# The order of two bias products behind each even quad's lin product

## The diff under test

Behind an even quad's lin product the two bias products change places: the one that opens the next (odd) quad's bank is issued first, together with its wait for `added[q + 1]`, and the one that closes the even quad's bank and signals `lin_done[q]` second.

```diff
                 if q % 2 == 0:
+                    bias(b, q + 1, True)
                     bias(b, q, False).then_inc(lin_done[q], 1)
-                    bias(b, q + 1, True)
                 else:
                     last.then_inc(lin_done[q], 1)
```

## The computation

```python
h = jnp.maximum(_layernorm(x, axis=-1), 0.0)
W = jax.nn.relu(edge_attr @ mlp_w1 + mlp_b1) @ mlp_w2 + mlp_b2
messages = W * h[dst]
agg = jax.ops.segment_sum(messages, src, num_segments=h.shape[0])
x = x + (h + agg) @ lin_w + lin_b
```

## Where the time went without the edit

| | |
|---|---|
| time, median of 3 runs | 747.19 us (747.11 to 748.22) |
| the profiled execution's own time | 746.06 us |
| its span | 744.3 us |
| PE / DVE / ACT / POOL busy in the span | 75% / 76% / 65% / 82% |
| granted TensorE clock in the stretch 60 to 345 us | 1.00 (2.4 GHz) |
| bias product (L453) | x196, 379 ns each by its record |

### Profiler output for the unedited kernel

One profiled execution on the slowest core, in us unless ns is written; L12 is line 12 of the kernel. 1 busy time (PEld: TensorE's weight loads), 2 busy tenths in 40 slices (PEclk: granted clock), 3 DMA queues, 4 the chain that ended last, 5 costly groups with the idle time before them and its releaser, 6 DMA issues.

```text
span 744.3 us, 14420 instructions
## 1 busy us (share of the span) xinstructions
PE 555.5 (75%) x3649; PEld 414.2 (56%) x3649; DVE 565.7 (76%) x2576; ACT 481.2 (65%) x1155; POOL 612.5 (82%) x651
## 2 busy tenths in 40 slices
PE   3999999999999999999999999999998200000000
PEld 2778887887888888888555565555566200000000
DVE  8999999999999999999899999999999200000000
ACT  5898899999999999998677777777776000000000
POOL 4888888888888888888388888888888888888883
PEclk9999999999999999999999999999999555555555
DMA  8799998999999998995466766666676444444432
GB/s 316 258 331 332 343 341 330 350 332 344 338 333 335 346 336 334 349 336 202 130 115 117 127 118 114 114 114 117 116 127 111 51 35 36 35 35 35 35 35 18
DMA packets 79306, 147.39 MB, mean 198 GB/s; under 512 B 9623, under 2 KB 60492, under 8 KB 66990
## 3 DMA queue, kind: packets, MB, share of 16 engines
q1 hardware_dynamic: 44574, 121.26, 46.3%
q0 software_dynamic: 34704, 25.85, 24.9%
HBM read 69.67 MB, written 77.40 MB: 198 GB/s over the span
## 4 chain that ended last, share of the span: by engine, by line
PE 47%; DVE 19%; POOL 18%; issue 10%; DMA 2%; ACT 1%; DVEq 1%; SPq 0%; POOLq 0%
PE ps L462 22%; POOL out_dram L398 18%; PE ps L447 14%; DVE eqs L941 8%; PE ps L453 7%; DVE stat L924 3%; PE ps L543 1%; DVE stat L835 1%; DVE xs L967 1%; PE ps L475 1%; PE ps L527 1%; DMA xs<-x_dram 1%; DMA out_dram<-xdst,sidx 1%; ACT hne L682 1%; DVE chain L798 1%
## 5 line engine op out<-in xcount | busy, mean ns | idle before, releaser
L398 POOL DMA_INDIRECT out_dram<-xdst,sidx x196 | 304.7, 1555 | 70.1 <-issue 54.9
L625 ACT ACTIVATE hn<-xs,chain 128x128 f32<-128x128 f32 x539 | 232.1, 487 | 2.3 <-DVE chain L822 2.3
L363 POOL DMA_INDIRECT xdst<-x_dram,dst_i x196 | 192.0, 979 | 33.1 <-issue 33.1
L462 PE MATMUL ps<-lw_sb,hT 128*128 128x128 f32 x1568 | 212.4, 279 | 0.0
L462 PEld LDWEIGHTS ps<-lw_sb,hT 128*128 128x128 f32 x1568 | 191.1, 192 | 4.2 <-issue 1.2
L835 DVE BATCH_NORM_STATS2 stat<-xs 128x6 f32<-128x128 f32 x776 | 176.9, 274 | 0.0
L830 DVE TENSOR_TENSOR xs<-ps,xs 128x512 f32<-128x512 f32 x196 | 134.1, 684 | 7.5 <-PE ps L453 2.1
L447 PE MATMUL ps<-ident,hn 128*128 128x128 f32 x784 | 126.7, 285 | 12.9 <-ACT hn L625 12.4
L357 POOL TENSOR_SCALAR hn<-xs,chain 128x128 f32<-128x128 f32 x245 | 110.4, 454 | 16.5 <-DVE chain L822 9.0
L447 PEld LDWEIGHTS ps<-ident,hn 128*128 128x128 f32 x784 | 85.3, 142 | 62.9 <-issue 51.8
L941 DVE SCALAR_TENSOR_TENSOR eqs<-ps,srcg,before 128x384 bf16<-128x384 f32 x196 | 117.0, 608 | 0.2 <-issue 0.2
(11 more groups left out here) (106 smaller groups left out, 514.9 us busy)
## 6 DMA issues: line engine op xcount, KB each, us to landing
xs<-x_dram SPq DMA_DIRECT2D x48, 1024.0 KB, 7.3
out_dram<-xs SPq DMA_DIRECT2D x48, 1024.0 KB, 5.2
y_dram<-xdst SPq DMA_DIRECT2D x49, 256.0 KB, 2.6
xs<-attr_t_dram SPq DMA_DIRECT2D x49, 100.0 KB
xdst<-x_dram,dst_i POOLq DMA_INDIRECT x196
out_dram<-xdst,sidx POOLq DMA_INDIRECT x196, 3.3
xs<-x_dram SPq DMA_DIRECT2D x2, 512.0 KB, 4.3
out_dram<-xs SPq DMA_DIRECT2D x4, 256.0 KB
```

Source lines behind the costliest of these rows:

```text
L363: nc.gpsimd.indirect_dma_start(xdst[:, t, :], None, x, bass.IndirectOffsetOnAxis(ap=dst_i[:, t:t + 1], axis=0)).then_inc(gathered_early if ...
L398: nc.gpsimd.indirect_dma_start(out, bass.IndirectOffsetOnAxis(ap=sidx[:, t:t + 1], axis=0), xdst[:, t, :], None, compute_op=ALU.add).then_ ...
L462: last = nc.tensor.matmul(ps[:, QUADS + q, k * P:(k + 1) * P], hT[:, q, k * P:(k + 1) * P], lw_sb[:, :], start=(q % 2 == 0 and k == 0), st ...
L625: last = nc.scalar.activation(hn[:, q, k, :], xs[:, s, t, :], ACT.Identity, bias=chain[:, s, 7, t:t + 1], scale=chain[:, s, 6, t:t + 1])
```

## Measured

Slower: a run takes 1.9% more time than it did.

| | before | after |
|---|---|---|
| time, median of 5 runs | 747.19 us (745.49 to 748.22) | 760.16 us (759.33 to 761.07) |
| span of the profiled execution | 744.3 us | 759.2 us |
| PE / DVE busy in the span | 75% / 76% | 74% / 75% |
| DVE / PE share of the chain of waits | 19% / 47% | 40% / 20% |

The ratio is 1.0187, with a 95% interval of 1.0175 to 1.02. The changed kernel is slower by 13 us, and I had forecast no change.

A forecast was written before the change was run, and what follows sets the result against it. The prediction took TensorE alone to bound the node stage, with its pace unchanged. The terms summed to 0 us, with at most 0.3 us left over from the last batches, giving 747.2 us, within 745.5 to 749.3 us.

The forecast's parts named there:

- The wait for `added`: Node stage, odd quad's bank: the wait must be over 0.27 us earlier, leaving 0.67 us of 0.94, still met before TensorE arrives.
- 3.7 us of slack: Quad 0's closing product to VectorE's add of that bank: `lin_done` 0.27 us later only shrinks the slack to 3.4 us.
- My second claim: End of node stage: only there VectorE waits for closing products; 0.27 us more goes into its 1.42 and 0.61 us idle.
- strongest loss: TensorE's issue: moved wait or signal costs 0.05 us in each of 98 pairs, 4.9 us; slower by over 0.2% had 0.18.

## Review

### Why the prediction was wrong

**What was right.** The change removes and adds no work, and TensorE's pair of bias products keeps its length. The wait for `added`, which moved ahead, shows no cost, as I had said, but the room I gave it was misread: I set VectorE's add of quad 3 (until 302.75 us) against the pair at 303.42 and found 0.67 us. That pair opens quad 1's bank, whose add had run from 298.50 to 299.19 us in the kernel before, so the room was 4.2 us; the claim held with a wrong reading behind it. With the old order of products and only the signal as late as in the new order, the kernel took 761.0 us, as much as the changed kernel's 760.2. So the one thing that acts is that `lin_done` of the even quads comes one product later.

**The step that failed.** I gave the signal of quad 0 3.7 us of slack, by matching the pair of bias products at 299.79 us with VectorE's add of quad 0 at 303.77 us. That pair was quad 2's. Quad 0's is the pair at 303.42 us in the chain of waits; its record begins at 303.35, and VectorE adds the bank 0.42 us later. The slack was nil. The order of the program shows it: the turn in front of quad 0's lin product is quad 2's, the only one that waits for ScalarE in each batch, and VectorE's add behind three statistics steps (303.03 us) is quad 0's. After the change VectorE stood 0.30 us in front of that add, in each batch. My second claim, that only the last batches would see the later signal, fell with it.

**Where the lost time lies.** In the steady part of the node stage a batch grew from 6.97 to 7.28 us, by 0.31 us; times 49 this is the 14.9 us between the spans of the two profiled executions. It has two parts; the large one is read from the traces and tested, the small one is an estimate.

The small part is the later signal's own. With one GpSimd tile fewer, so that GpSimd limits neither order, a batch took 6.89 us with the old order and 7.01 us with the new one, 741.6 and 747.7 us (6.1 us apart, or 8.6 by their ratios to the kernel before, since they ran at different times). The signal comes 0.21 us later (from the record of the pair to the add it is 0.63 us instead of 0.42), and the loop passes on 0.12 of it, since VectorE had some room before its next add (from quad 0's add to quad 1's it is 1.58 us with the new order, 1.70 with the old). In the kernel before, GpSimd's round of 6.97 us was the limit and hid 0.08 of these 0.12. What shows is 0.04 us a batch, some 2 us of the kernel.

The large part, the main cause of the measured loss, is the last step of the variance on VectorE (L798), which stands on the loop, because ScalarE's root waits for it. It takes 16 elements a partition and went from 0.158 to 0.422 us in each batch: 0.26 us, times 49 about 13 us. It is held up by GpSimd, which normalizes quad 3 at that moment. Four readings say so. In the changed kernel quad 3's normalizing starts at 306.14 us and L798 ends at 306.38, where in the kernel before it had ended 0.14 us ahead of that normalizing. The end of the long step goes with GpSimd and not with its own start: 0.24 to 0.30 us behind the start of the normalizing in each batch from 90 to 340 us, also with only the signal made late, where it starts earlier against GpSimd and takes 0.50 us. With nothing changed but this normalizing moved behind the next gather, L798 was back at 0.165 us and the time fell from 760.2 to 751.3 us, while L822, now the step beside that normalizing, went from 0.151 to 0.275 us; with the same move the old order took 749.5 us, so that 13 us between the orders shrank to between 1.8 and 3.5 us. And in the changed kernel with one of quad 3's two tiles taken from GpSimd, L798 was at 0.165 us and the kernel at 747.7 us.

The Trainium skill's page "SBUF — State Buffer", section "Who interferes with whom", says that a VectorE instruction with two SBUF inputs contends with a GpSimd instruction that reads SBUF, and one with at most one SBUF input, outside the two-port modes, does not. The trace agrees for L798, which has two, and for the statistics steps (L835), which have one and took 0.274 us on average before and after. With one of quad 3's two tiles taken from GpSimd it is otherwise: there the normalizing began 0.14 to 0.22 us behind L798's start, much as in the changed kernel (0.14 to 0.17), and L798 was free. The measurement decides there, and why the second tile matters is not shown.

**One pair alone.** With only quad 0's pair swapped the kernel took 747.05 us against 746.15, although VectorE waited 0.29 us for the closing product in each batch. With only quad 2's pair swapped two executions took 748.5 and 748.9 us and two 762.2 and 762.0; only the one of 748.5 was traced, so no run shows that the long ones have the hold. What the later signals do is to bring VectorE's steps into another position against GpSimd's round; where that ends in the hold, the longer batch makes GpSimd wait for the scales (about 0.3 us in each batch), and so ties it to VectorE at the very distance at which the hold recurs. That the rhythm keeps itself up in this way is argued from the timelines. What picks it at the start, and why the hold needs GpSimd's second tile, stays open.

**The range.** The prediction named 752.1 us as its strongest loss, from a cost in TensorE's issue. No run shows such a cost. The range up to 749.3 us was far too narrow for a kernel in which TensorE, VectorE and GpSimd were all nearly full in the stage (from 60 to 345 us of the kernel before, 284.8, 279.3 and 251.4 us busy of 285, GpSimd's gaps between instructions not counted), so that one step's date could upset the others.

### What to carry to other kernels

Before a slack is read off a timeline, tie each record to its loop index by following one batch from signal to reader; equal records repeat, and the wrong neighbour turns a slack of nothing into one of 3.7 us. An engine that shows no idle time in front of a wait may still be released at that very moment: compare the start with the producer's end (here 0.42 us from the record of the pair to the add) before calling the wait met. Where several engines are near full in one loop, the large loss may lie in a short step held up by another engine's work: compare the durations of the same line before and after, not the waits alone, and check by moving that other engine's work.

### What the runs showed of the hardware

A step of 16 elements a partition took anything from 0.16 to 0.53 us by where GpSimd stood. In the changed kernel a batch early in the stage shows the longest, on VectorE's and then GpSimd's timeline:

```profile
51.07 0.53 DVE L798 SCALAR_TENSOR_TENSOR chain<-chain 128x16 f32<-128x16 f32 x1
```

```profile
51.33 0.91 POOL L357 TENSOR_SCALAR hn<-xs,chain 128x128 f32<-128x128 f32 x2
```

The step started 0.26 us ahead of the normalizing and ended 0.27 us behind its start. One batch earlier it started 0.27 us ahead (44.06 and 44.33 us) and took 0.16 us. So a hundredth of a microsecond between two recorded starts lay between no hold and one of over a third of a microsecond.

In the kernel before, too, the step was held in the first batches, there beside a gather. VectorE's and then GpSimd's timeline of the kernel before, early in the stage:

```profile
28.35 0.26 DVE L798 SCALAR_TENSOR_TENSOR chain<-chain 128x16 f32<-128x16 f32 x1
```

```profile
27.77 0.98 POOL L363 DMA_INDIRECT xdst<-x_dram,dst_i  x1 [0.17 <-issue]
28.79 0.45 POOL L357 TENSOR_SCALAR hn<-xs,chain 128x128 f32<-128x128 f32 x1
```

The step ends at 28.61 us, 0.84 us behind the gather's start and ahead of any normalizing. One batch earlier it took 0.35 us, from 21.22 to 21.57, again 0.84 us behind the start of a gather at 20.73. With only quad 2's pair swapped the step's 0.195 us ended at the same 0.84 (0.83 to 0.85). Up to about 85 us a batch took 7.04 us in this kernel, and 6.97 behind that, with L798 at 0.158. So the kernel before has two rhythms of its own; whether this is why its median was 746 us beside some runs and 749 beside others is not shown.

The second thing is that one program, with only quad 2's pair swapped, took 748.5 and 762.2 us in turn at the same clock, so that a median over its four executions, 755.4 us, is a time that none of them took. That the two are steady rhythms of one program is argued, not traced; what a trace shows is the kernel before, with its 7.04 us and then 6.97 us a batch in one execution.

The third is that work taken off an engine that the chain of waits never named made the kernel faster: with one normalizing of 0.45 us moved from GpSimd to ScalarE in each batch, the old order went to 741.6 us, a ratio of 0.9909, although the chain of the kernel before ran over TensorE alone in this stage. GpSimd's gathers and normalizings, 4 x 0.98 + 5 x 0.45 = 6.2 us, had filled the 6.97 us together with the gaps between them.
